# Causal mask of the second attention's second pass: GpSimd selects on the exponentials in place of mask matmuls

### What does this kernel compute?

```python
scores = jnp.einsum('bqgjd,bkgd->bgjqk', q, k) / np.sqrt(HD).astype(np.float32)
mask = qpos[:, None] < qpos[None, :]
scores = jnp.where(mask, -jnp.inf, scores)
w = jax.nn.softmax(scores, axis=-1)
ctx = jnp.einsum('bgjqk,bkgd->bqgjd', w, v).reshape(b, s, D)
```

### What does the change do?

The mask matmuls of pass 2 go, and the score matmuls open their banks themselves. After the exponentials of a step with a diagonal block, GpSimd sets the masked elements of that block (128 by 128, in SBUF) to zero, in place. `weigh` waits for these selects where its key tile has a diagonal block. GpSimd's building of groups 2 and later moves between the selects: that of group g+2 comes behind the select of step 10 of turn g. Pass 1 keeps its mask matmuls.

```diff
+    DIAGONAL = [n for n in range(STEPS) if P2[ORDER[n][0]][1] >= 4 * P2[ORDER[n][0]][0]]
+    SELECTED = {ORDER[n]: i + 1 for i, n in enumerate(DIAGONAL)}
...
             def pass2(g, n):
...
-                if diag >= 0:
-                    for h in range(2):
-                        at = 2 * (STEPS * g + n) + h
-                        pe.wait_ge(s_exp, at + 1)
-                        pe.matmul(p2_ps[at % BANKS][:, diag:diag + P], ident_b[:], mask_k[:], start=True, stop=False, skip_group_check=True)
                 for h in range(2):
                     at = 2 * (STEPS * g + n) + h
                     rows = slice(ROWS * h, ROWS * h + ROWS)
                     pe.wait_ge(s_exp, at + 1)
                     pe.matmul(p2_ps[at % BANKS][:, lo:512], kt[g % TRIPLE][rows, k * P:(k + 1) * P],
-                              qt[g % TRIPLE][p][rows, h2 * 512 + lo:(h2 + 1) * 512], start=(diag < 0), stop=True,
-                              skip_group_check=True).then_inc(s_p2, 1)
+                              qt[g % TRIPLE][p][rows, h2 * 512 + lo:(h2 + 1) * 512], start=True, stop=True).then_inc(s_p2, 1)
...
             def weigh(g, s):
...
-                pe.wait_ge(s_exp, 2 * (STEPS * g + LAST[s]) + 2 + BANKS)
+                if (s, 1) in SELECTED:
+                    pe.wait_ge(s_sel, 2 * (len(DIAGONAL) * g + SELECTED[s, 1]))
+                else:
+                    pe.wait_ge(s_exp, 2 * (STEPS * g + LAST[s]) + 2 + BANKS)
...
+            def select(g, n):
+
+                s, p = ORDER[n]
+                first = P2[s][3]
+                for h in range(2):
+                    pool.wait_ge(s_exp, 2 * (STEPS * g + n) + h + 1 + BANKS)
+                    block = ex[s % RING][2 * p + h][:, first:first + P]
+                    pool.affine_select(out=block, in_=block, compare_op=ALU.is_ge, fill=0.0, base=0,
+                                       pattern=[[1, P]], channel_multiplier=-1).then_inc(s_sel, 1)
+
             pool.wait_ge(s_init, 6)
+            for g in range(2):
+                build(g)
+                values(g)
             for g in range(G1):
-                build(g)
+                for n in range(STEPS):
+                    if n in DIAGONAL:
+                        select(g, n)
+                    if n == LAST[HALF - 1]:
+                        if g + 2 < G1:
+                            build(g + 2)
+                        if 2 <= g + 1 < G1:
+                            values(g + 1)
```

More of the change, by code:

```diff
@@ L1194, in layer1_heads @@
     s_p2, s_exp, s_av, s_sum = st.sem("p2"), st.sem("exp"), st.sem("av"), st.sem("sum")
-    s_dve, s_pool, s_init = st.sem("dve"), st.sem("pool"), st.sem("init")
+    s_dve, s_pool, s_init, s_sel = st.sem("dve"), st.sem("pool"), st.sem("init"), st.sem("sel")
     P1 = []
@@ L1293, in pass2 @@
                 h2, k, lo, first = P2[s]
-                diag = k * P - h2 * 512
                 if s == 0:
@@ L1410, in build @@
                 ks = qkv[:, :, D + g * HD1:D + (g + 1) * HD1].unsqueeze(2).to_broadcast([P, NT, 2, HD1])
-                vs = qkv[:, :, D + G1 * HD1 + g * HD1:D + G1 * HD1 + (g + 1) * HD1]
                 qs = qkv[:, :, g * GS1 * HD1:(g + 1) * GS1 * HD1].rearrange("p t (j d) -> p t j d", j=GS1)
@@ L1421, in build, with values @@
                 pool.tensor_tensor(q4[:, :, :, part[2]], qs, q4[:, :, :, part[0]].bitcast(F32), ALU.subtract).then_inc(s_qa, 1)
+            def values(g):
                 if g >= 2:
                     pool.wait_ge(s_av, SLOTS * (g - 1) + RING)
+                vs = qkv[:, :, D + G1 * HD1 + g * HD1:D + G1 * HD1 + (g + 1) * HD1]
                 pool.tensor_copy(va[g % 2][:, :, 0:HD1], vs).then_inc(s_va, 1)
+            def select(g, n):
[6 more added lines that the diff above has]
+                                       pattern=[[1, P]], channel_multiplier=-1).then_inc(s_sel, 1)
             pool.wait_ge(s_init, 6)
+            for g in range(2):
+                build(g)
+                values(g)
             for g in range(G1):
-                build(g)
+                for n in range(STEPS):
[6 more added lines that the diff above has]
+                            values(g + 1)
         @block.vector
```

### What does the profiler show before the change?

How to read it: one execution, slowest core, us unless ns; L and a number is a source line. 1 busy time by engine, 2 the same in 40 slices (tenths; PEclk the granted TensorE clock), 3 DMA queues, 4 the chain that set the end, 5 groups by cost and what they waited for, 6 DMA issues and landing times. The chain is left out here.

```text
span 3587.8 us, 55331 instructions
## 1 busy us (share of the span) xinstructions
PE 3146.9 (88%) x18912; PEld 2527.5 (70%) x18912; DVE 2161.1 (60%) x5009; ACT 1630.5 (45%) x2586; POOL 68.3 (2%) x122
## 2 busy tenths in 40 slices
PE   4999999977996999869849999999779969998698
PEld 4999999966875544448649999999668755444486
DVE  5677777655663666363556777776556636663635
ACT  3555555542222466633235555555422324666332
POOL 0000000000000000000000000000000000000000
PEclk9999999998998799989969999999889987999899
DMA  1000000011411000022110000000114110000221
GB/s 51 18 18 18 18 18 18 10 59 47 111 52 36 1 1 1 15 68 70 53 51 18 18 18 18 18 18 10 59 48 111 52 36 1 1 1 18 66 70 53
DMA packets 119011, 122.47 MB, mean 34 GB/s; under 512 B 24640, under 2 KB 82752, under 8 KB 118848
## 3 DMA queue, kind: packets, MB, share of 16 engines
q1 hardware_dynamic: 118848, 120.39, 11.5%
HBM read 103.59 MB, written 16.78 MB: 34 GB/s over the span
## 5 line engine op out<-in xcount | busy, mean ns | idle before, releaser
L549 PE MATMUL heads_fill<-heads_w,xT_hi 128*128 128x384 f32 x2048 | 531.3, 340 | 12.9 <-DVE heads_w L743 12.9
L1449 DVE TENSOR_REDUCE heads_mx<-heads_p 128x1 f32<-128x512 f32 (+3 forms) x768 | 391.8, 552 | 215.3 <-PE heads_p L1288 102.5
L586 PEld LDWEIGHTS heads_agg_ps<-heads_vn,heads_attn 128*128 128x128 f32 x4096 | 490.8, 192 | 25.1 <-DVE heads_attn L785 3.8
L586 PE MATMUL heads_agg_ps<-heads_vn,heads_attn 128*128 128x128 f32 x4096 | 493.2, 275 | 4.5 <-ACT heads_agg L677 2.4
L1029 PE MATMUL gu_gu<-xT_hi,gu_w 128*128 128x512 f32 x1408 | 449.8, 401 | 42.5 <-DVE gu_w L1083 42.5
L785 DVE TENSOR_TENSOR heads_attn<-heads_aff 128x1024 f32<-128x1024 f32 x256 | 313.2, 1224 | 253.4 <-PE heads_agg_ps L586 150.4
L1373 ACT ACTIVATE heads_ex<-heads_p 128x512 f32<-128x512 f32 (+3 forms) x768 | 335.4, 493 | 148.5 <-PE heads_p L1308 145.1
L549 PEld LDWEIGHTS heads_fill<-heads_w,xT_hi 128*128 128x128 f32 x2048 | 368.4, 190 | 16.3 <-DVE heads_w L743 13.7
L1029 PEld LDWEIGHTS gu_gu<-xT_hi,gu_w 128*128 128x128 f32 x1408 | 268.7, 191 | 109.2 <-issue 44.1
L549 PE MATMUL heads_fill<-heads_w,xT_lo 128*128 128x384 f32 x1024 | 344.2, 336 | 0.0
L664 ACT ACTIVATE heads_aff<-heads_sim,heads_hc 128x1024 f32<-128x1024 f32 x256 | 285.3, 1114 | 128.1 <-PE heads_sim L575 122.3
(11 more groups left out here) (203 smaller groups left out, 4233.7 us busy)
## 6 DMA issues: line engine op xcount, KB each, us to landing
w_raw<-in_Wkv SPq DMA_DIRECT2D x32, 384.0 KB, 4.3
gu_raw_gu<-in_gu_words SPq DMA_DIRECT2D x22, 512.0 KB, 4.6
out_wraw<-in_Wo SPq DMA_DIRECT2D x40, 256.0 KB, 3.2
w_raw<-in_Wqg SPq DMA_DIRECT2D x32, 256.0 KB, 3.6
mid<-out_new SPq DMA_DIRECT2D x32, 256.0 KB, 2.0
down_x<-mid SPq DMA_DIRECT2D x32, 256.0 KB, 2.7
gu_sc_gu<-in_gu_scales SPq DMA_DIRECT2D x22, 256.0 KB, 4.4
gu_raw_down<-in_down_words SPq DMA_DIRECT2D x22, 256.0 KB, 3.2
```

Source lines behind the costliest of these rows:

```text
L549: mm = pe.matmul(out, xT[x][:, k, j * P:(j + 1) * P], w[y][:, k, :], start=(k == 0 and (x, y) == PAIRS[0]), stop=(k == KD - 1 and (x, y) = ...
L586: mm = pe.matmul(agg_ps[:, t, :], attn[j % 2][:, t * P:(t + 1) * P], vn[e][:, j, :], start=(j == 0 and t % HALF == 0), stop=(j == NT - 1), ...
L1449: dve.tensor_reduce(mx[p][:, h, i, lo // 512:lo // 512 + 1], p1_ps[at % BANKS][:, 0:used], AX.X, ALU.max).then_inc(s_max, 1)
```

### What were the times without the change?

| what | value |
|---|---|
| time, median of 3 (lowest to highest) | 3600.68 us (3599.64 to 3601.7) |
| the profiled execution's own time, and its span | 3589.43 us, 3587.8 us |
| granted TensorE clock, mean of the span | 0.938 |
| busy over the span: PE, DVE, ACT, POOL | 88%, 60%, 45%, 2% |
| pass 2's mask matmuls, line 1303 | 512, of 229 ns median; idle before them for ACT 109.3 us |
| PE, DVE, ACT, POOL busy from 1240 to 1530 us, inside the stage | 265.0, 170.3, 189.0, 21.3 us of 290 |
| granted clock from 1240 to 1530 us | 0.98 |
| first exponential of the stage, last one in the first batch item | 1199.5 us, 1512.2 us |

### Faster or slower?

The edit cost 0.71% of the run time.

The changed kernel took 3625.7 us, median of four runs (3605.29 to 3631.19), and the kernel before 3600.16 us on the same chip: a ratio of 1.0071 with a 95% interval of 1.0047 to 1.0096. It is slower by some 25 us, where 65 us less had been forecast. The profiled execution took 3605.29 us, with a granted clock of 0.923 over the span, where it was 0.938 before. The other three took longer, at clocks of 0.913 to 0.918.

The account below looks back on a forecast made before the run. TensorE was taken to bound the second attention, in a loop with ScalarE. Mask pairs worth 56 to 79 us and part of ScalarE's wait were put together at about 65 us: 3600.68 less 65 gives 3535 us, range 3500 to 3570.

Parts of the forecast that it names:

- TensorE sets the pace in the second attention: Second attention: TensorE, busy 265 of 290 us and taking work in order, sets the pace, in a loop with ScalarE.
- The build behind step 10 costs at most a few short stalls: GpSimd's build starts behind step 10; two selects and the keys' instructions take about 2.5 us, so few short stalls.
- The 3.3 us allowed for them: Time from the build's start behind step 10 to its keys being wanted at step 14: about 3.3 us.
- The selects stay off the path: GpSimd's two selects a step take 0.7 us with signals, beneath a step's 1.6 us; `weigh` comes three steps later.
- The strongest way to a slower time is that selects run long beside VectorE: Around a turn's end, selects at 1.2 us each delay `weigh` some 5 us: about 3615 us; chance of slower 0.06.
- The removed matmuls are worth 65 us: 256 mask pairs out of TensorE's queue, 56 to 79 us, with some of ScalarE's 145.1 us wait: together about 65 us.

### Why was the prediction wrong?

The forecast was 65 us less; measured were some 25 us more (ratio 1.0071, interval 1.0047 to 1.0096). The main cause is the new place of GpSimd's build of a later group's keys and queries, which the change moved along with the masks, from behind step 5 to behind step 10 of the 24 steps of a turn. There it runs while VectorE closes a half turn (12 steps of pass 1) with a cast and a subtraction of 16 elements a partition, 0.18 and 0.19 us each. These waited for GpSimd's instructions and took 0.60 and 1.20 us; TensorE stood for 1.55 us at a bank that VectorE freed late, and its clock was 0.70 in the 5 us in which that wait ended and 0.61 in the next 5, where it had been 1.00. Twelve builds in a run meet VectorE so. With the build put behind step 6, and nothing else altered, the changed kernel is faster than the kernel before (ratio 0.9951). The kernel before with its build put behind step 10 is as slow as the changed one (ratio 1.0073), though it has all mask matmuls and no select. The half turn with a meeting took 23.48 us where it takes 19.91 us with the build behind step 6, 3.57 us more; the twelve together took 287.1 us in one profiled execution and 244.8 us in the other, 42 us more. The two ratios, 1.0071 and 0.9951, lie 43 us apart as well, which is luck in part: the medians, each less that of the kernel before, differ by 31 us and the two profiled executions by 20 us. In these the stretch behind the last pair of pass 1, at a lower clock with the build behind step 6, took 14.8 us more there over both batch items.

Point by point:

- *TensorE sets the pace in the second attention.* Right: in the changed kernel's half turn without a meeting it was busy for 17.35 of 17.88 us.
- *The build behind step 10 costs at most a few short stalls.* This is the step that failed. It compared the build only with the step at which its keys are wanted (14), and asked only about waits for GpSimd's result. No such wait came: in the changed kernel the keys were built by 1304.18 us and first used at 1308.49 us. (The 3.3 us allowed for them was misread in the kernel before: it counts from the end of four exponentials of which only the first two are step 10's; from their end, 1299.18 us, to the keys' first use at 1303.55 us it is 4.4 us.) But the whole build takes some 4.0 us (1302.64 to 1306.64 us), and only its keys were counted. That VectorE ends step 11 with operations on SBUF alone, on the way to TensorE, was in the timeline of the kernel before (1301.68 to 1302.30 us), 2.5 us behind the last exponential of step 10 and so within such a build. The forecast did not look at what the build would run beside.
- *The selects stay off the path.* Right: a select took 292 ns among the rest, and with the build behind step 6 a turn took 37.77 us without selects and 37.80 us with them.
- *The strongest way to a slower time is that selects run long beside VectorE.* The pair of engines was right and the direction wrong: GpSimd's instructions kept their lengths (the longest of the build 1.27 us before and after), VectorE's small ones waited, and it was the build and not the selects that they met.
- *The removed matmuls are worth 65 us.* Too much, even with the collision gone. With the build behind step 6 a turn fell from 39.65 to 37.80 us, 1.85 us for 16 pairs of mask matmuls, or 30 us for 16 turns; the pairs had been priced at 0.22 to 0.31 us each, 3.5 to 5 us a turn. Scores without a mask still wait for ScalarE to free their bank: over five turns their weight loads waited 32.9 us for it, where masks and scores together had waited 29.4 us before. The whole run gained about 18 us by the ratio (0.9951 of 3591 us) and 6 us by the medians, outside the forecast range too. In the profiled execution the stage's middle, from the end of the fourth half turn of pass 1 to that of the last, gained 11.1 us in each batch item (225.4 us for 236.5), and the stage's two ends lost 10.4 us over both batch items, at a lower clock.
- *The clock* stood in no term of the sum. When TensorE's wait was filled with 14 matmuls whose results are overwritten, the clock stayed at 1.00 behind ten of the twelve meetings (ahead of the other two it was at 0.50 already), and the ratio came to 1.0019. The twelve half turns with a meeting took 264.6 us then, for 287.1 us with the wait idle and 244.8 us without meetings: of the 42 us that the meetings cost, some 22 were clock, and some 20 the wait, or the matmuls in it.

The Trainium skill, in "SBUF — State Buffer", section "Who interferes with whom", says that VectorE's copies and casts in their two-port modes, and its two-input operations with both inputs in SBUF beside a GpSimd instruction that reads SBUF, share a port pair with GpSimd, and that whichever comes second waits for the whole instruction. By that rule the trace agrees for the most part: VectorE's cast ended 0.04 us after GpSimd's, the subtraction 0.05 us after, and the maxima, which read PSUM, kept their mean of 552 ns (553 after). That this cast ran in a two-port mode is not shown by any run here. And the first of the three operations, with two inputs in SBUF, began 0.10 us before the recorded end of a GpSimd cast and took 0.18 us all the same.

What stays open: why the clock is low at the two ends of the stage in some of these executions. With the build behind step 6 and the masks out, the clock was 0.61 from 1220 to 1235 us and 0.61 from 1480 to 1510 us of the profiled execution, where it had been 1.00 and 0.89. Putting the masks back in the first and the last turn alone brought the clock back at one of two starts and in one of two last turns, and the ratio was 0.9971, so that they matter is not shown. Against it stands that the changed kernel, also without masks, had a clock of 0.94 behind its last pair of pass 1, where the build behind step 6 had 0.68.

### What carries over to other kernels?

When work of an idle engine is moved, look at what the other engines do at its new place, and not only at who waits for its result: a 0.2 us operation of VectorE that touches only SBUF can be held for as long as the GpSimd instruction beside it, here up to 1.2 us. In this kernel long GpSimd instructions are better placed beside VectorE's reads of PSUM, which kept their length. And price a new wait of a busy TensorE with the clock behind it: here a wait of 1.55 us made a half turn 3.6 us longer.

### What did the runs show of the hardware?

Behind 5 us in which TensorE was busy for 4.93 us, a wait of 1.55 us went with a fall of its clock: 0.70 in the 5 us in which the wait ended, 0.61 in the next, and 1.00 again in the third. With the same wait filled by matmuls nobody reads, all stayed at 1.00, and the kernel was faster for 168 more matmuls, by some 19 us by the ratios and 11 us by the medians. A fall does not always follow: in the kernel before with its build put behind step 10, the clock stayed at 1.00 behind two waits of 1.13 and 1.14 us, while one of 1.12 us was followed by a half turn at 0.86. The time of one and the same kernel goes with this clock as well: with the build behind step 6, seven runs took 3554.43 us at a mean clock of 0.937 up to 3588.23 us at 0.925.
